# Mamba-2 mixer and mixture of experts on 8 cores: expert weights in two places with the tiles interleaved, and weighted rows added to the output by an accumulating scatter

## The chip, the cores and the metric

The kernel runs on all 8 cores of one Trainium2 chip. Each core takes half of one of four sequences (1024 tokens of 2048) and works alone; the cores exchange nothing. The metric is the device time in microseconds of the slowest core. A core has TensorE (PE), VectorE (DVE), ScalarE (ACT), GpSimd (POOL) and SyncE (SP); data moves by DMA, whose transfers are issued by POOL or SP and share the core's 16 DMA engines.

## The reference

One layer: `x = x + mixer(layernorm(x))`, then `x = x + ffn(layernorm(x))`. The change lies in the second line alone:

```
scores = sigmoid(x @ router_w.T)                  # 16 experts
topk_idx = top_k(scores + e_bias, 4)              # 4 experts per token
topk_w = scores at topk_idx, divided by their sum
for each expert:                                  # gate_up 1536 x 2048, down 2048 x 768
    g, u = split(x @ gu_w.T)
    y = silu(g) * u @ d_w.T
    acc = acc + c[:, None] * y                    # c: the token's weight for this expert, or 0
out = acc + silu(x @ shared_gate.T) * (x @ shared_up.T) @ shared_down.T
```

A token thus goes to 4 of 16 experts, and its output is a weighted sum of 4 rows, the shared expert's row and the residual x.

## The kernel before

Three stages follow each other on a core: `mixer`, `out_proj_ln2` and `experts`. During the first two, POOL also issues 192 DMAs (`cast_rows`, line 83) that turn the gate and up weights of all experts from float32 to bfloat16 in `wg_scr`, in HBM. Their completion is counted in `d_cast`, one semaphore for each pair of experts.

`experts` begins with the shared expert: 8 tiles of 128 tokens (`gu_shared`, `dn_shared`) with the weights `wsh` at 72 KB from the start of the stage's memory. Beside it DVE picks the experts (`choose`), works out the weights (`weights`, into `ck`) and where each token's rows lie (`places`); then 32 calls of `one_hot` write two one-hot matrices for each, which PE multiplies (`tables`) into a table of which token sits in which place. DVE's `tables` and `slots` turn this into three lists of indices for indirect DMAs: `widx` (the rows of an expert's weights for each tile), `idxt` (the tokens to gather) and `idxy` (the rows to scatter to). The shared result with x added goes to `base_scr`.

The routed part has NT = 47 tiles of 128 places. Each expert fills as many tiles as it needs, one after the other, so 128 places of a tile belong to one expert; tiles left over are computed on whatever lies in memory. An expert's weights are 12 blocks of gate and up (three DMAs of 2.1 MB, bfloat16) and 6 blocks of down (six DMAs of 1.05 MB, read as float32 and written as bfloat16). They lie in one place, `wr`. For a tile that does not begin an expert, the entries of `widx` are out of bounds: the DMAs are issued and move nothing.

PE's order for tile x is: `gu(x)` in three groups j of 16 matmuls (line 1354), `dn(x - 1)` in four groups of 6 (line 1370), `x_transpose(x + 1)` of the gathered tokens `xg` (line 1341), `h_transpose` (line 1330). A `gu` group waits for its third of the weights (`d_g[j]`), `dn` for all six down blocks (`d_d`). ACT and DVE copy `pd` to `y` (lines 1428 and 1611), two quarters each.

POOL's queue is in order. For tile x it waits until group j of `gu(x - 1)` is done (`s_gu`) and then issues the gate and up fetch for x (line 1214), three times; waits until `dn(x - 2)` is done and issues the six down fetches for x - 1 (line 1229); gathers the tokens of tile x + 1 (line 1237); and scatters `y` of tile x - 2 to `y_scr` (line 1245), a plain indirect write of 1.05 MB in full tiles. `xg` and `y` have three buffers.

After tile 46, SP loads from `y_scr` the four rows of each token (`yk`, 8 DMAs of 4.2 MB, line 1182), DVE multiplies each by its weight in `ck` and adds it to the base rows `bt` (line 1642, 32 instructions), which SP had loaded again from `base_scr` (line 1168), and SP stores the output (line 1176).

Of the kernel before, what the change touches and what calls it, by code (L numbers as in the profile page):

```python
# [51 lines left out]
NCK = 402  # L52
# [5 lines left out]
def _route_consts():  # L58
# [11 lines left out]
    c[:, 401] = np.arange(128) + 1  # L70
    return c
# [7 lines left out]
def cast_rows(gpsimd, din, wg_scr, d_cast, first, last):  # L79

    for q in range(first, last):
        e, k = q // 12, q % 12
        gpsimd.dma_start(out=wg_scr[k // 4][e * 128:(e + 1) * 128, 2048 * (k % 4):2048 * (k % 4) + 2048],  # L83
                         in_=din["wex"][q * 128:(q + 1) * 128, :]).then_inc(d_cast[e // 2], 16)
# [963 lines left out]
def experts(nc, ctx, din, x2_scr, xl_scr, wg_scr, y_scr, base_scr, out_hbm, g_xln2f, A0, d_cast,  # L1048
            cid, cones, cltri, crt):

# [8 lines left out]
    wr = at("wr", [128, 18, 2048], BF16, offset=A0)  # L1059
    wsh = at("wsh", [128, 18, 2048], BF16, offset=A0 + 72 * K)  # L1060

    Gm = at("Gm", [128, 8, 16, 16], BF16, offset=A0 + 48 * K)
    Em = at("Em", [128, 8, 16, 16], BF16, offset=A0 + 52 * K)
    lxe = at("lxe", [128, 48, 16], F32, offset=A0 + 59 * K)
    e16 = at("e16", [128, 16, 16], F32, offset=A0 + 62 * K)
    wk = at("wk", [128, 8, 16], F32, offset=A0 + 63 * K)
    pos = at("pos", [128, 8, 16], F32, offset=A0 + 63 * K + 512)
    ohl = at("ohl", [128, 32, 128], BF16, offset=A0 + 64 * K)
    ohr = at("ohr", [128, 32, 96], BF16, offset=A0 + 48 * K)
    tabs = at("tabs", [128, 96], F32, offset=A0 + 54 * K)  # L1070
    tabz = at("tabz", [128, 48], F32, offset=A0 + 54 * K + 384)
    tabk = at("tabk", [128, 48], F32, offset=A0 + 54 * K + 576)
    tabn = at("tabn", [128, 2, 48], I32, offset=A0 + 54 * K + 768)
    posi = at("posi", [128, 4, 8], I32, offset=A0 + 55 * K + 128)
    tili = at("tili", [128, 4, 8], I32, offset=A0 + 55 * K + 256)
    tilf = at("tilf", [128, 4, 8], F32, offset=A0 + 55 * K + 384)
    lanf = at("lanf", [128, 4, 8], F32, offset=A0 + 55 * K + 512)
    posk = at("posk", [128, 4, 8], F32, offset=A0 + 55 * K + 640)

    xg = [at(f"xg{i}", [128, D], BF16, offset=A0 + (144 + 4 * i) * K) for i in range(3)]  # L1080
# [704 lines left out]
```

## Time and profile before

| | us |
|---|---|
| median of 3 runs | 3185.28 (3166.03 to 3188.03) |
| the profiled execution | 3178.9 |
| its span on core 2, the slowest | 3177.3 |
| spans of the other cores | 3105.6 to 3159.7 |
| PE busy in the span | 2323.0 (73%) |
| POOL busy | 982.6 (31%) |

On core 2 the experts stage is read as four stretches: the shared expert (to about 1902 us), the routed tiles (first `gu` matmul at 1905.25 us, last `dn` group begun at 3047.24 us), and the final sum (3058 us to the end). The page gives shares over the whole span, so a stage is read from the stretches and from the timeline, and the order of the waits from the chain that ended last.

### The profile page before, as it was taken

The page shows a single profiled execution, that of the slowest core. Times are in us where ns is not written, and L with a number is a line of the kernel's source. Part 1 is how long each engine was busy: PE and PEld are TensorE (multiplying, and loading weights), DVE is VectorE, ACT ScalarE, POOL GpSimd, SP SyncE. Part 2 cuts the span into 40 slices and gives each one's busy share as a digit, 9 for nine tenths or more (in the row PEclk, how much of TensorE's full clock was granted, in tenths as well). Part 3 has the DMA queues.
Part 4 walks back from the last instruction along what each step waited for, and adds up shares of the span by engine and source line. Part 5 has one row for each costly group of instructions (what it writes and reads, how often), then busy time and mean ns, then how long its engine had stood idle before and what let it go on. Part 6 is the DMA issues. An engine that isn't in the chain of part 4 may idle for free. (4 is left out here: it accounts for less than half of the span.)

```text
span 3177.3 us, 35025 instructions; the slowest of 8 cores (3105.6 to 3177.3 us)
## 1 busy us (share of the span) xinstructions
PE 2323.0 (73%) x12306; PEld 1094.9 (34%) x12306; DVE 1084.6 (34%) x2199; ACT 614.7 (19%) x871; POOL 982.6 (31%) x1084
## 2 busy tenths in 40 slices
PE   3789898898888897159773888776776777578830
PEld 1334444344434443024331344333333333233410
DVE  5536555555555566102122341111111111011137
ACT  1333322332233233000001011111111111111200
POOL 1014433343343333201001003443444444445510
PEclk9889999999999998579886899898988898899965
DMA  6379999999999999899998556666867676883059
GB/s 169 103 112 159 159 152 153 153 154 157 156 154 153 155 156 147 130 196 149 143 191 198 167 180 224 170 174 176 267 167 199 180 240 170 199 258 87 1 157 371
DMA packets 174152, 539.11 MB, mean 170 GB/s; under 512 B 61216, under 2 KB 77856, under 8 KB 155552
## 3 DMA queue, kind: packets, MB, share of 16 engines
q0 software_dynamic: 133040, 363.61, 62.5%
q1 hardware_dynamic: 40944, 173.27, 18.4%
q8 instruction: 104, 1.70, 0.2%
q14 instruction: 64, 0.52, 0.1%
HBM read 1075.16 MB, written 188.22 MB: 398 GB/s over the span
## 5 line engine op out<-in xcount | busy, mean ns | idle before, releaser
L376 PE MATMUL pin<-xln,wb 128*128 128x512 bf16 (+1 forms) x3248 | 788.5, 399 | 123.6 <-DMA wb<-w1b 105.0
L1354 PE MATMUL pg<-wr,xT 128*128 128x512 bf16 x2256 | 519.5, 390 | 116.0 <-DMA wr<-wg_scr,widx 76.8
L376 PEld LDWEIGHTS pin<-xln,wb 128*128 128x128 bf16 (+1 forms) x3248 | 322.3, 102 | 525.8 <-issue 205.3
L1370 PE MATMUL pd<-wr,hT 128*128 128x512 bf16 x1128 | 284.0, 411 | 178.7 <-DMA wr<-wdx,widx 163.9
L1229 POOL DMA_INDIRECT wr<-wdx,widx x276 | 273.0, 989 | 405.6 <-PE pd L1370 318.5
L1354 PEld LDWEIGHTS pg<-wr,xT 128*128 128x128 bf16 x2256 | 220.5, 100 | 400.1 <-issue 163.1
L1454 DVE TENSOR_TENSOR h<-sg,pg 128x256 bf16<-128x256 bf16 x165 | 69.2, 421 | 725.3 <-ACT sg L1404 517.1
L1370 PEld LDWEIGHTS pd<-wr,hT 128*128 128x128 bf16 x1128 | 115.2, 104 | 342.2 <-issue 239.4
L340 POOL TENSOR_TENSOR acc<-acc,gsq 128x1024 f32<-128x1024 f32 x32 | 75.2, 2349 | 505.0 <-ACT gsq L658 505.0
L1214 POOL DMA_INDIRECT wr<-wg_scr,widx x138 | 138.0, 1000 | 227.0 <-PE pg L1354 138.2
L1404 ACT ACTIVATE sg<-pg 128x256 bf16<-128x256 f32 x165 | 63.2, 383 | 703.4 <-PE pg L1354 402.9
L988 PE MATMUL pm<-g_xln2f,ynb 128*128 128x512 bf16 x512 | 120.4, 399 | 97.9 <-DMA g_xln2f<-w2t 97.9
L815 DVE TENSOR_SCALAR acsB<-acsB,acsT 128x128 f32<-128x128 f32 x512 | 179.3, 471 | 10.9 <-DMA acsB<-acs_scr 10.9
L1611 DVE COPY y<-pd 128x512 f32<-128x512 f32 x94 | 64.9, 690 | 321.9 <-PE pd L1370 317.8
L384 PE MATMUL pc<-xr,dg 128*128 128x512 bf16 x528 | 140.5, 389 | 29.2 <-ACT xc L585 29.1
L988 PE MATMUL pm<-w2b,ynb 128*128 128x512 bf16 x512 | 122.0, 402 | 23.0 <-DMA w2b<-w2t 23.0
L585 ACT ACTIVATE xc<-pc,cvb 128x512 bf16<-128x512 f32 x132 | 90.7, 687 | 216.5 <-PE pc L384 216.1
L83 POOL DMA_DIRECT2D wg_scr<-wex x192 | 100.3, 548 | 101.3 <-PE pm L988 100.9
L1017 DVE SCALAR_TENSOR_TENSOR x2sb<-pm,g_rs,xres 128x512 f32<-128x512 f32 x32 | 24.0, 750 | 282.5 <-PE pm L988 250.7
L1428 ACT ACTIVATE y<-pd 128x512 f32<-128x512 f32 x94 | 56.0, 596 | 287.6 <-PE pd L1370 286.9
L988 PEld LDWEIGHTS pm<-g_xln2f,ynb 128*128 128x128 bf16 x512 | 51.6, 102 | 166.2 <-issue 111.5
L1300 PE MATMUL pg<-wsh,g_xln2f 128*128 128x512 bf16 x384 | 91.2, 400 | 23.7 <-DMA wsh<-wsx 23.7
(201 smaller groups left out, 2394.5 us busy)
## 6 DMA issues: line engine op xcount, KB each, us to landing
wg_scr<-wex POOLq DMA_DIRECT2D x192, 512.0 KB, 45.5
wb<-w1b POOLq DMA_DIRECT2D x67, 512.0 KB, 30.4
acsB<-acs_scr SPq DMA_DIRECT2D x64, 512.0 KB, 19.9
yk<-y_scr SPq DMA_DIRECT2D x8, 4096.0 KB, 29.0
xt<-xall SPq DMA_DIRECT2D x16, 1024.0 KB, 4.9
eacB<-eac_scr SPq DMA_DIRECT2D x64, 256.0 KB, 11.9
wsh<-wsx POOLq DMA_DIRECT2D x18, 512.0 KB, 42.4
yn_scr<-g SPq DMA_DIRECT2D x32, 256.0 KB, 11.2
```

The costliest lines, as they stand in the source:

```text
L83: gpsimd.dma_start(out=wg_scr[k // 4][e * 128:(e + 1) * 128, 2048 * (k % 4):2048 * (k % 4) + 2048], in_=din["wex"][q * 128:(q + 1) * 128, ...
L340: gpsimd.tensor_add(acc[:, :], acc[:, :], gsq[:, :]).then_inc(s_acc, 1)
L376: mm = tensor.matmul(pin[gq % 2][0:m, 0:n], wb[q % 4][:, kc * m:(kc + 1) * m], xln[:, kc, t0:t0 + n], start=(kc == 0), stop=(kc == KC - 1))
L384: mm = tensor.matmul(pc[:, :], dg[slot][:, tap, :], raw[:, ts * 512 + tap:ts * 512 + tap + 512], start=(tap == 0), stop=(tap == 3))
L585: scalar.activation(dst, pc[:, :], AF.Silu, bias=cvb[:, tile:tile + 1]).then_inc(s_cs, 1)
L815: op = vector.tensor_scalar(acsB[h % 4][:, c, :], acsB[h % 4][:, c, :], acsT[:, c, h:h + 1], 0.0, op0=ALU.subtract, op1=ALU.min)
L988: mm = tensor.matmul(pm[g % 4][:, :], ynb[:, kc, tt * 128:(tt + 1) * 128], w2[og % 2][:, kc, :], start=(kc == 0), stop=(kc == 31))
L1214: gpsimd.indirect_dma_start(out=block(j), out_offset=None, in_=wg_scr[j][0:256 * (pair + 1), :], in_offset=bass.IndirectOffsetOnAxis(ap=wi ...
L1229: gpsimd.indirect_dma_start(out=wr[:, 12 + k, :], out_offset=None, in_=din[f"wdx{k}"][:, :], in_offset=bass.IndirectOffsetOnAxis(ap=widx[: ...
L1300: mm = tensor.matmul(pg[j][:, :], xlT[:, kc, tt * 128:(tt + 1) * 128], wf[:, c0:c0 + 512], start=(kc == 0), stop=(kc == KC - 1))
L1354: mm = tensor.matmul(pg[j][:, :], xT[x % 2][:, kc, :], wf[:, c0:c0 + 512], start=(kc == 0), stop=(kc == KC - 1))
L1370: mm = tensor.matmul(pd[d % 2][:, :], hT[x % 2][:, kc, :], wr[:, 12 + kc, db * 512:(db + 1) * 512], start=(kc == 0), stop=(kc == 5))
```

## The change

Weights: `wr` becomes two places, `wr[0]` at 0 and `wr[1]` at 72 KB (where `wsh` was, and still is until the shared expert is done). The order in which the tiles are computed becomes a list of slots: slot s uses `wr[s % 2]`; even slots take tiles 0 to 23 in turn, odd slots tiles 24 to 46 (`HALF` = 24). `by_slot` and `by_tile` write the lists of indices in this order. Tile 24 always fetches its expert's weights, also where it does not begin an expert (`ncut`). The fetches for slot x + 2 are issued as `gu(x)`'s groups end, those of down for slot x + 1 after `dn(x - 1)`. `xg` has four buffers.

Result: the weights of the tokens come through the same table product, as three bfloat16 pieces (`ckp`), so `one_hot` writes 144 more columns and the table is 240 wide instead of 96. The list `wsl` holds one weight for each place, and the copies of `pd` to `y` multiply by it. The shared result goes straight to `out`, which has 128 rows more, and each tile's rows are added there by an indirect DMA with `compute_op=ALU.add`, issued when the one before it has landed. Places without a token add to the 128 extra rows (in the tiles left over too). `base_scr`, `y_scr`, `bt`, `yk` and the final sum go. The first fetch waits for all 192 casts.

```diff
-                sync.wait_ge(s_dn, 32)
-                for tt in range(8):
-                    sync.dma_start(out=bt[tt][:, :], in_=base_scr[tt * 128:(tt + 1) * 128, :]
-                                   ).then_inc(d_bt, 16)
-                sync.wait_ge(s_dn, 4 * (8 + NT))
...
-                    sync.dma_start(out=yk[tt % 3][:, :, :],
-                                   in_=y_scr[tt * 512:(tt + 1) * 512, :].rearrange("(p k) d -> p k d", k=4)
-                                   ).then_inc(d_last[tt % 3], 16)
...
                 def scatter(x):
                     gpsimd.wait_ge(s_evA, 2 * x + 2)
                     gpsimd.wait_ge(s_evD, 2 * x + 2)
+
+                    if x == 0:
+                        gpsimd.wait_ge(d_b[0], 64)
+                        gpsimd.wait_ge(d_b[1], 80)
+                    else:
+                        gpsimd.wait_ge(d_y[(x - 1) % 3], 16 * ((x - 1) // 3 + 1))
                     gpsimd.indirect_dma_start(
-                        out=y_scr[:, :], out_offset=bass.IndirectOffsetOnAxis(ap=idxy[:, x:x + 1], axis=0),
-                        in_=y[x % 3][:, :], in_offset=None,
-                        bounds_check=r_row, oob_is_err=False).then_inc(d_y[x % 3], 16)
-
-
-                gpsimd.wait_ge(d_cast[0], 16 * 24)
-                for j in range(3):
-                    gpsimd.dma_start(out=block(j), in_=wg_scr[j][0:128, :]).then_inc(d_g[j], 16)
+                        out=out_hbm[:, :], out_offset=bass.IndirectOffsetOnAxis(ap=idxy[:, x:x + 1], axis=0),
+                        in_=y[x % 3][:, :], in_offset=None, bounds_check=r_row, oob_is_err=True,
+                        compute_op=ALU.add).then_inc(d_y[x % 3], 16)
+
+
+                gpsimd.wait_ge(d_cast, 16 * 12 * NE)
+                for j in range(2):
+                    gpsimd.dma_start(out=block(0, j), in_=wg_scr[j][0:128, :]).then_inc(d_g[0][j], 16)
                 gpsimd.wait_ge(s_tab, 1)
                 gpsimd.wait_ge(s_idx, 1)
+                gpsimd.dma_start(out=block(0, 2), in_=wg_scr[2][0:128, :]).then_inc(d_g[0][2], 16)
...
+                gpsimd.wait_ge(s_gu, 22)
+                fetch(1, 0)
                 gpsimd.wait_ge(s_gu, 24)
                 for x in range(3):
                     gather(x)
-                for x in range(1, NT + 2):
-                    if x < NT:
-                        fetch_gu(x)
-                    if 1 <= x - 1 < NT:
-                        fetch_dn(x - 1)
-                    if 3 <= x + 1 < NT:
-                        gather(x + 1)
-                    if 0 <= x - 2 < NT:
-                        scatter(x - 2)
+                for j in range(1, 3):
+                    fetch(1, j)
+                gpsimd.wait_ge(s_dn, 32)
+                fetch_dn(1)
+                for x in range(NT + 1):
+                    if x + 3 < NT:
+                        gather(x + 3)
+                    if x + 2 < NT:
+                        for j in range(3):
+                            gpsimd.wait_ge(s_gu, 3 * (8 + x) + j + 1)
+                            fetch(x + 2, j)
+                    if 2 <= x + 1 < NT:
+                        gpsimd.wait_ge(s_dn, 4 * (8 + x))
+                        fetch_dn(x + 1)
+                    if x >= 1:
+                        scatter(x - 1)
...
+                    for i in range(3):
+                        vector.tensor_scalar(ohr[:, q, 96 + 48 * i:144 + 48 * i], crt[:, 0:48],
+                                             tilf[:, k, tt:tt + 1], ckp[:, i, q:q + 1],
+                                             op0=ALU.is_equal, op1=ALU.mult)
...
-                        vector.tensor_copy(y[x % 3][:, db * 512:(db + 1) * 512], pd[1][:, :]
-                                           ).then_inc(s_evD, 1)
+                        vector.tensor_scalar(y[x % 3][:, db * 512:(db + 1) * 512], pd[1][:, :],
+                                             wsl[:, x:x + 1], None, op0=ALU.mult).then_inc(s_evD, 1)
```

What stands in POOL's queue behind the shared weights before the change; `wr` is the one place of the weights:

```order
L1204 DMA wsh<-wsx 128x2048 x6
L1253 DMA wr<-wg_scr 128x8192 x3
L1257 DMA wr<-wdx 128x2048 x6
L1237 DMA xg_13432<-xl_scr,idxt 128x2048
L1237 DMA xg_13433<-xl_scr,idxt 128x2048
L1237 DMA xg_13434<-xl_scr,idxt 128x2048
L1214 DMA wr<-wg_scr,widx 128x8192 x6
L1229 DMA wr<-wdx,widx 128x2048 x6
L1237 DMA xg_13432<-xl_scr,idxt 128x2048
L1245 DMA y_scr<-y_13437,idxy 4096x2048
L1214 DMA wr<-wg_scr,widx 128x8192 x3
```

The same place after it; `wr_13413` is `wr[0]` and `wr_13414` is `wr[1]`:

```order
L1235 DMA wr_13413<-wg_scr 128x8192 x2
L1238 DMA wr_13413<-wg_scr 128x8192
L1240 DMA wr_13413<-wdx 128x2048 x6
L1198 DMA wr_13414<-wg_scr,widx 128x8192
L1213 DMA xg_13434<-xl_scr,idxt 128x2048
L1213 DMA xg_13435<-xl_scr,idxt 128x2048
L1213 DMA xg_13436<-xl_scr,idxt 128x2048
L1198 DMA wr_13414<-wg_scr,widx 128x8192 x2
L1205 DMA wr_13414<-wdx,widx 128x2048 x6
L1213 DMA xg_13437<-xl_scr,idxt 128x2048
L1198 DMA wr_13413<-wg_scr,widx 128x8192 x3
```

Two fetches of gate and up (2.1 MB each: the last third for slot 0, and the first third for slot 1) now stand between the index lists and the first gather. In the steady part of the routed tiles each turn of POOL's loop reads as follows after the change, with the semaphores for which a row waits:

```order
L1213 DMA xg_13435<-xl_scr,idxt 128x2048 [waits e_xt]
L1198 DMA wr_13413<-wg_scr,widx 128x8192 [waits e_gu] x3
L1205 DMA wr_13414<-wdx,widx 128x2048 [waits e_dn]
L1205 DMA wr_13414<-wdx,widx 128x2048 x5
L1227 DMA out<-y_13441,idxy 1152x2048 [waits e_evA,e_evD,e_dy0]
```

The gather moved from behind the weights to ahead of them, gate and up fetches go to one place and down fetches to the other, and the scatter also waits for the scatter before it (`e_dy0`). SP's queue ended before with this:

```order
L1176 DMA out<-bt_13443 128x2048
L1182 DMA yk_13449<-y_scr 128x8192
L1176 DMA out<-bt_13444 128x2048
L1176 DMA out<-bt_13445 128x2048
L1176 DMA out<-bt_13446 128x2048
L1176 DMA out<-bt_13447 128x2048
L1145 UNCONDITIONAL_BRANCH
```

and ends now with the stores of the shared result:

```order
L1161 DMA y_13440<-x_scr 128x2048
L1168 DMA out<-y_13441 128x2048
L1161 DMA y_13441<-x_scr 128x2048
L1168 DMA out<-y_13440 128x2048
L1168 DMA out<-y_13441 128x2048
L1172 DMA out<-y_13441 128x2048
L1153 UNCONDITIONAL_BRANCH
```

All that SP did after the last tile is gone from its queue.

## Rows read from the trace of the kernel before

**Rows 1.** The page: busy time, and PE and DMA in 40 slices.
```profile
PE 2323.0 (73%) x12306; PEld 1094.9 (34%) x12306; DVE 1084.6 (34%) x2199; ACT 614.7 (19%) x871; POOL 982.6 (31%) x1084
...
PE   3789898898888897159773888776776777578830
...
DMA  6379999999999999899998556666867676883059
```

**Rows 2.** Cores: span, mean granted clock (1 is 2.4 GHz).
```profile
core 2: 3177.3 us, clock 0.879
...
core 6: 3159.7 us, clock 0.876
```

**Rows 3.** Stretches of core 2: length, busy of each engine, granted clock, DMA share, GB/s.
```profile
1905.00:2890.00 985.00, 713.14 (x3645) 329.17 (x3646) 128.07 (x232) 156.91 (x271) 412.59 (x415) 0.90 0.73 200
2890.00:3053.00 163.00, 140.80 (x752) 66.77 (x751) 26.06 (x48) 31.47 (x56) 88.92 (x90) 0.97 0.08 17
3059.00:3173.00 114.00, 0.00 (x0) 0.00 (x0) 75.04 (x32) 0.00 (x0) 0.00 (x0) 0.50 0.96 359
```

**Rows 4.** Groups by line, 1905 to 3054 us: busy, mean ns, idle before and releasers.
```profile
L1354 PE MATMUL pg<-wr,xT 128*128 128x512 bf16 x2256 | 519.5, 390 | 116.0 <-DMA wr<-wg_scr,widx 76.8 <-DVE xT L1600 32.3 <-issue 5.7
L1370 PE MATMUL pd<-wr,hT 128*128 128x512 bf16 x1127 | 283.8, 411 | 178.7 <-DMA wr<-wdx,widx 163.9 <-ACT y L1428 14.0 <-DVE y L1611 0.8
```

**Rows 5.** Timeline of PE, two tiles left over: start, us, instructions, idle before.
```profile
2908.33 10.52 PE L1354 MATMUL pg<-wr,xT 128*128 128x512 bf16 x48 [0.89 <-DVE xT L1600]
...
2927.22 10.52 PE L1354 MATMUL pg<-wr,xT 128*128 128x512 bf16 x48 [0.89 <-DVE xT L1600]
```

**Rows 6.** Timeline of PE, a tile that begins an expert.
```profile
2687.24 6.37 PE L1354 MATMUL pg<-wr,xT 128*128 128x512 bf16 x16 [3.83 <-DMA wr<-wg_scr,widx]
...
2724.34 6.62 PE L1370 MATMUL pd<-wr,hT 128*128 128x512 bf16 x24 [12.92 <-DMA wr<-wdx,widx]
```

**Rows 7.** Timeline of POOL, the same tile's first gate-up and first down fetch.
```profile
2659.78 1.02 POOL L1214 DMA_INDIRECT wr<-wg_scr,widx  x1 [0.30 <-issue]
...
2699.55 0.99 POOL L1229 DMA_INDIRECT wr<-wdx,widx  x1 [4.21 <-PE pd L1370]
```

**Rows 8.** Stretches within that tile: gate and up in flight, then down.
```profile
2661.00:2687.00 26.00, 16.65 (x80) 7.19 (x77) 3.25 (x6) 3.96 (x7) 11.94 (x12) 0.85 1.01 333
...
2713.00:2724.00 11.00, 0.00 (x0) 0.00 (x0) 0.42 (x1) 0.00 (x0) 0.99 (x1) 0.67 1.05 172
```

**Rows 9.** The chain that ended last, its end: start, us, what.
```profile
3047.24 7.32 PE pd L1370 x24
...
3056.13 2.10 DMA y_scr<-y,idxy
...
3058.73 29.11 DMA yk<-y_scr
...
3170.84 2.35 DVE bt L1642
```

**Rows 10.** Timeline, all engines, from the index lists to the first routed matmul.
```profile
1874.26 3.18 POOL L1257 DMA_DIRECT2D wr<-wdx  x6 [172.31 <-DVE idxy L1571]
...
1902.06 1.86 PE L1341 MATMUL px<-g_idbf,xg 128*128 128x128 bf16 x16 [8.76 <-DMA xg<-xl_scr,idxt]
...
1905.25 13.44 PE L1354 MATMUL pg<-wr,xT 128*128 128x512 bf16 x48 [1.32 <-DVE xT L1600]
```

**Rows 11.** Timeline of DVE, one-hot matrices of two shared tiles, and what follows.
```profile
1811.09 0.29 DVE L1538 TENSOR_SCALAR ohl<-g_rt,lanf 128x128 bf16<-128x128 f32 x1
...
1815.61 1.08 DVE L1454 TENSOR_TENSOR h<-sg,pg 128x256 bf16<-128x256 bf16 x3
...
1825.44 0.41 DVE L1454 TENSOR_TENSOR h<-sg,pg 128x256 bf16<-128x256 bf16 x1
1828.07 0.42 DVE L1454 TENSOR_TENSOR h<-sg,pg 128x256 bf16<-128x256 bf16 x1 [2.23 <-ACT sg L1404]
```

**Rows 12.** The casts to `wg_scr`: duration ns, first and last start.
```profile
L83 POOL DMA_DIRECT2D wg_scr<-wex x192: 515/554/594, 179.4 to 1537.4; - x192
```

More of the change, by code:

```diff
@@ L1076, in experts @@
[L1076 to L1080, printed above, removed]
-    xT = [at(f"xT{i}", [128, KC, 128], BF16, offset=A0 + (156 + 4 * i) * K) for i in range(2)]
-    y = [at(f"y{i}", [128, D], F32, offset=A0 + (176 + 8 * i if i < 2 else 164) * K) for i in range(3)]
-    bt = [at(f"bt{i}", [128, D], F32, offset=A0 + (72 + 8 * i) * K) for i in range(8)]
@@ L1085, in experts @@
-    yk = [at(f"yk{i}", [128, 4, D], F32, offset=A0 + (32 * i if i < 2 else 140) * K) for i in range(3)]
+    wr = [at(f"wr{i}", [128, 18, 2048], BF16, offset=A0 + 72 * K * i) for i in range(2)]
+    wsh = wr[1]
+    lxe = at("lxe", [128, 48, 16], F32, offset=A0 + 32 * K)
+    e16 = at("e16", [128, 16, 16], F32, offset=A0 + 35 * K)
+    wk = at("wk", [128, 8, 16], F32, offset=A0 + 36 * K)
+    pos = at("pos", [128, 8, 16], F32, offset=A0 + 36 * K + 512)
+    o = A0 + 37 * K
+    tabs = at("tabs", [128, 240], F32, offset=o)
@@ new lines, in experts @@
+    ckr = at("ckr", [128, 32], F32, offset=o + 2496)
+    ohl = at("ohl", [128, 32, 128], BF16, offset=A0 + 40 * K)
+    ohr = at("ohr", [128, 32, 240], BF16, offset=A0 + 48 * K)
+    Gm = at("Gm", [128, 8, 16, 16], BF16, offset=A0 + 64 * K)
+    Em = at("Em", [128, 8, 16, 16], BF16, offset=A0 + 68 * K)
+    xg = [at(f"xg{i}", [128, D], BF16, offset=A0 + (144 + 4 * i) * K) for i in range(4)]
+    xT = [at(f"xT{i}", [128, KC, 128], BF16, offset=A0 + (160 + 4 * i) * K) for i in range(2)]
+    y = [at(f"y{i}", [128, D], F32, offset=A0 + (176 + 8 * i if i < 2 else 168) * K) for i in range(3)]
@@ L1220, in fetch_gu @@
[L1220 to L1227 removed]
+                        out=block(s, j), out_offset=None, in_=wg_scr[j][:, :],
+                        in_offset=bass.IndirectOffsetOnAxis(ap=widx[:, s:s + 1], axis=0),
@@ L1495, in weights @@
                         vector.wait_ge(s_v.h, m)
+                    rest = ck[:, :, :].rearrange("p k t -> p (k t)")
+                    for i in range(2):
+                        m = s_v.up(vector.tensor_copy(ckb[:, i, :], rest))
+                        vector.wait_ge(s_v.h, m)
+                        m = s_v.up(vector.tensor_copy(ckp[:, i, :], ckb[:, i, :]))
+                        vector.wait_ge(s_v.h, m)
+                        less = (ckr, ckp[:, 2, :])[i]
+                        m = s_v.up(vector.tensor_sub(less[:, :] if i == 0 else less, rest, ckp[:, i, :]))
+                        vector.wait_ge(s_v.h, m)
+                        rest = ckr[:, :]
                 def places():
@@ L1697, in build @@
     d_glob = E(nc.semaphore("d_glob"))
-    d_cast = [E(nc.semaphore(f"d_cast{i}")) for i in range(NE // 2)]
+    d_cast = E(nc.semaphore("d_cast"))
     A0 = (nc.sbuf_base + 63) // 64 * 64
@@ L1782 @@
         b, h = core // 2, core % 2
-        out[b, h * TOK:(h + 1) * TOK, :] = res.results[core]["out"]
+        out[b, h * TOK:(h + 1) * TOK, :] = res.results[core]["out"][0:TOK]
     return out
```

186 lines of the change are left out of this document (76 added, 110 removed).

## The prediction

> **What bounds the kernel now.** I read the cores first: core 2 ends last, with a span of 3177.3 us; core 6 has 3159.7 [rows 2]. The page's slices then show PE at 7 or 8 tenths in the routed tiles while DMA is at 5 to 8 tenths: neither is full [rows 1]. So I read that stage by stretches. From 1905 to 2890 us PE is busy 713 of 985 us and DMA has a share of 0.73; from 2890 to 3053 us PE works almost without a gap and DMA moves nothing (0.08): these are tiles left over, about eight. From 3059 us on no matmul runs; DMA is at 0.96 and DVE adds up [rows 3].
>
> Two tiles left over start 18.9 us apart (2908.33 and 2927.22) [rows 5]. That is what a tile costs PE when it waits for no weights, and 47 of them make 888 us. The routed stage took from 1905.25 [rows 10] to 3054.6 (3047.24 + 7.32) [rows 9], or 1149 us. Of the 261 us of difference the groups by line name 76.8 (gate and up) and 163.9 (down) as waits for weights, 241 in all [rows 4]; the other 20 are restarts: the 24 matmuls after a long wait take 6.62 to 7.3 us instead of about 5.3, at a granted clock of 0.67 [rows 6, 8, 9].
>
> One load shows how these waits arise. Its first fetch goes out at 2659.78 and its last third lets `gu` go at 2687.24, so `gu` waited 3.83 us for that third; the down blocks are asked for only at 2699.55, after the `dn` before, and `dn` starts at 2724.34 after 12.92 us of waiting [rows 6, 7]. In between the DMA engines stood still. While they work they are full (share 1.01 and 1.05): gate and up land at 333 GB/s, down at 172 GB/s of bfloat16, which is 344 GB/s of the float32 that is read [rows 8]. **The price of the queue is thus 3.0 us per MB read**, and an expert (12.58 MB) costs 37.7 us. As a test on the whole stretch: 15 loads (565), 39 gathers of 0.52 MB (61) and 4096 scattered rows of 8 KB (33.6 MB, 101) make 727 us, and 0.73 of 985 is 719 [rows 3].
>
> The end is the last term. The last scatter goes out at 3056.13, the first `yk` load at 3058.73, the last sum ends at 3173.2 [rows 9], and the store fills the rest: 118.6 us after 3058.7, bound by DMA at 359 GB/s [rows 3].
>
> **The change part by part,** for core 2.
>
> Start of the stage, +21.6. DVE writes three more one-hot pieces per call, 24 per shared tile. Eight calls of three instructions take 4.5 us now (1811.09 to 1815.61), so the three extra double that [rows 11]. In the tile of `places` DVE is already late (three products in a row follow at once), so +4.5 there. In the tiles after it the slack is 2.2 us ahead of the second product, and PE needs the products only in its next tile, so nothing; ahead of DVE's `tables` I take +3, and +1.5 for the 240-wide table and the four new instructions of `tables`. Sum 9. If that slack is not there, each of three tiles adds up to 4.5. Then the first gather stands behind 4.2 MB more (see the order above): 4.2 x 3.0 = 12.6. Now it lands at 1902.06, behind six down blocks issued at 1874.26 [rows 10], so the queue sets this start already. `gu(0)` then starts at 1926.9. Waiting for all casts costs nothing: the last was issued at 1537.4 [rows 12].
>
> The first 32 slots. A full stretch now holds two streams of loads. 39 used tiles with 16 experts give a load every 2.5 tiles; tiles 0 to 15 and 24 to 39 share these slots, so about 6 + 7 = 13 loads (the first excepted, tile 24 forced). A fetch has almost two tiles (2 x 18.9 - 3.5 = 34 us) to land in, against less than one before, and can run beside the other place's tile. So PE's waits shrink to what the queue cannot deliver: 13 x 37.7 = 490 us of loads, 32 x 0.52 x 3.0 = 50 of gathers, and 32 scatters. Their price is the unknown. **Below:** a plain write, 1.05 x 3.0 = 3.1 us. **Above:** source read, old rows read and result written one after the other, 9.4 us. I take two passes, 6.3 us, since an add must read twice as much as a copy and the price above goes by what is read: 201 us. Sum 741, more than PE's 32 x 18.9 = 605: **this part becomes bound by the DMA queue.** I let the idle that is left in the queue and the fetch already counted at the start cancel.
>
> A rule of the Trainium skill bears on that choice. Collectives: The Full Stack, section "The bandwidth ceiling: the fold count and why AG ≠ RS ≠ AR", says that an add in the DMA path is slower than a copy because it needs two source reads, at a measured ratio of 1.93. No row here shows an accumulating DMA; by the rule the sum is the one below, and by the plain write of this kernel it would be 106 us less.
>
> The last 15 slots. About 3 loads are left (113 us), with 15 scatters (95) below PE's 15 x 18.9 = 283.5. PE sets the pace; each load alone (37.7 and a scatter or two, against 34) still costs some 5 us: +15. The scatters of the tiles left over, which before moved nothing, hide here, and the eight reloads of `bt` (8.4 MB) that competed at the start are gone; I count no gain for them.
>
> Copies of `pd` with a factor work on the same 512 columns as now; ACT's two make PE wait 14.0 us in all [rows 4], and a tenth on top is about 2, left out. The final sum goes: after the last `dn`, a copy (0.7) and two scatters in a row (12.6), so 13.
>
> Sum: 1926.9 + 741 + 283.5 + 15 + 13 = 2979.4 against 3177.3, so -198. The profiled execution took 3178.9, which gives 2981; the median of the three runs is 6.4 higher, and I take half of that: **2985 us.** Core 6 could end as late as core 2: it was only 17.6 shorter [rows 2].
>
> **The rivals.**
> A, the forecast, 0.50, with 2945 to 3025 for itself (price of the queue 5% either way, 37 us).
> B, the add costs like a copy, 0.15: 32 x 3.1 less and 6 less at the end, 2880. For it: the engines move 359 GB/s in the final sum [rows 3], so the old rows' read might fit beside. Against: the queue is full when it works.
> C, the add costs three passes, 0.15: +100 in the first part, +20 in the rest: 3105.
> E, the change does not do what it says, 0.12: two loads meet in neighbouring slots and PE waits as long as now, 1149 us for the stage; only the final sum is gained. 1926.9 + 1149 + 13 = 3089, to 3125 with the repeated load of a core that has one: 3095. For it: the queue is in order, and starts of experts do not come evenly. Against: DMA stood still for a quarter of the stretch [rows 3].
> D, the other side, 0.08: the accumulating scatters chain. Each waits in POOL's queue for the one before, and behind it wait the gather and all fetches of the next slot, for which PE waits. At four passes (12.6 us) the first part is 943 us, the last 15 slots 315 with some 25 of stalls, the end 26: 3236 + 6, about 3240. It decides from about 11.8 us per scatter on.
>
> **How the numbers follow.** The range 2880 to 3110 holds B to C with E; outside lie D and the edges of B and C. A measurement of this kernel tells about 1% (32 us) from no change. Faster by over 1% (below 3153): A, B, C, E and none of D, less a little of C and E that might run further: 0.90. Within 1%: 0.03. Slower: 0.07.
>
> **What would show each step.** No `yk` and no DVE sum behind the last `dn`, and under 20 us after it (a wait for the last scatter). A DMA share of 0.9 or more over the first 600 to 750 us of the routed tiles and a fall after it: if PE's waits for weights stay near 241 us while the share stays near 0.73, it is E. The pitch of tiles in the last third 18.9 us. The bytes and engine time of the `out` scatters tell A from B and C; POOL waiting on its own scatter for many us per slot is D. The first routed matmul about 20 us later in its stage. Wrong altogether if the stage grows at an unchanged share.

## The result and the profile after

| | us, median (lowest to highest) | ratio to the kernel before |
|---|---|---|
| before | 3181.28 (3166.03 to 3188.03) | |
| after | 3041.72 (3020.39 to 3072.02) | 0.9545, 95% interval 0.9476 to 0.9614 |

The change makes the kernel 4.6% faster, 140 us; 198 were forecast for core 2 of the profiled execution, and 200 for the median. In some executions the cores of one die are granted a lower clock than the others (0.79 to 0.87 in the routed stage, against 0.90 or more); the ratios leave most such executions out, but not three of `again` and one of `plain_write`, and the stages below leave out every such core.

The cores of the profiled execution after the change (span, mean granted clock):

```profile
core 0: 3045.5 us, clock 0.888
core 1: 3031.0 us, clock 0.892
core 2: 3009.8 us, clock 0.899
core 3: 2987.5 us, clock 0.900
core 4: 2979.0 us, clock 0.898
core 5: 2916.8 us, clock 0.907
core 6: 2988.7 us, clock 0.893
core 7: 2926.1 us, clock 0.904
```

Core 2, on which the prediction is worked out and which ended last before [rows 2], is now 36 us ahead of core 0. The dies have come apart: before, their medians were 3123.9 and 3138.8, now 3020.4 and 2952.6. The page of core 0 after the change:

```profile
PE 2339.5 (77%) x12306; PEld 1098.0 (36%) x12306; DVE 1033.7 (34%) x2272; ACT 618.9 (20%) x871; POOL 1011.4 (33%) x1084
...
PE   3879988889888889617877399686866868588886
...
DMA  6479999999999999999999845999799988968748
```

Against [rows 1] the routed tiles show DMA at 9 tenths where 5 to 8 stood, and the last slices show PE at work where the final sum had it at 0. The stretches, in the columns of [rows 3]: first the 32 slots and then the last 15 of core 2, after it the same two of core 0 and of core 5:

```profile
1935.00:2690.00 755.00, 575.79 (x2928) 270.11 (x2984) 107.67 (x190) 134.44 (x222) 355.99 (x339) 0.91 0.93 214
2690.00:2994.00 304.00, 265.19 (x1390) 125.70 (x1416) 50.94 (x90) 62.98 (x107) 165.33 (x156) 0.98 0.66 134
```

```profile
1931.00:2712.00 781.00, 586.96 (x2986) 268.70 (x2985) 106.57 (x190) 131.82 (x222) 355.20 (x339) 0.89 0.92 210
2712.00:3026.00 314.00, 270.81 (x1416) 126.00 (x1415) 50.09 (x90) 61.44 (x106) 164.56 (x156) 0.97 0.69 150
```

```profile
1886.00:2608.00 722.00, 566.86 (x2985) 267.31 (x2986) 109.07 (x190) 135.09 (x222) 354.03 (x337) 0.92 0.94 219
2608.00:2900.00 292.00, 263.83 (x1416) 126.36 (x1416) 51.92 (x90) 64.23 (x107) 166.16 (x158) 0.98 0.76 153
```

The stage takes 1015 us on core 5, 1060 on core 2 and 1096 on core 0. The cores do not all have the same work: four of them move 9.44 MB more, as the bytes of core 0 and of core 2 show.

```profile
DMA packets 170840, 514.98 MB, mean 169 GB/s; under 512 B 57776, under 2 KB 74416, under 8 KB 152880
```

```profile
DMA packets 170840, 505.54 MB, mean 168 GB/s; under 512 B 58928, under 2 KB 75568, under 8 KB 153264
```

9.44 MB is what one expert's weights fill (6.3 MB of gate and up, 3.15 MB of down): on cores 0, 1, 4 and 6 tile 24 does not begin an expert, and the two places make them load its weights a second time. Cores 2, 3, 5 and 7 move 505.54 MB. Before the change, and in `add_only` below with its one place, all eight move the same. The DMA share of the first part is 0.92 to 0.94 on all three. The groups by line over the stage, core 0, then core 5:

```profile
L1347 PE MATMUL pg<-wr,xT 128*128 128x512 bf16 x2256 | 503.0, 382 | 61.6 <-DVE xT L1617 37.0 <-issue 13.1 <-DMA wr<-wg_scr,widx 8.7
L1363 PE MATMUL pd<-wr,hT 128*128 128x512 bf16 x1128 | 304.1, 424 | 176.3 <-DMA wr<-wdx,widx 94.1 <-ACT y L1421 59.8 <-issue 22.0
```

```profile
L1347 PE MATMUL pg<-wr,xT 128*128 128x512 bf16 x2256 | 503.3, 382 | 71.7 <-DVE xT L1617 39.2 <-DMA wr<-wg_scr,widx 29.6 <-DVE h L1447 2.5
L1363 PE MATMUL pd<-wr,hT 128*128 128x512 bf16 x1126 | 276.1, 406 | 112.3 <-DMA wr<-wdx,widx 110.8 <-ACT hT L1403 1.3
```

The waits for weights were 241 us on core 2 [rows 4]. They are now 83 there, 103 on core 0 and 140 on core 5. Core 0 waits 59.8 us for ACT's copies of `pd` instead and core 2 63, core 5 never does. The same moment of a tile shows where this wait arises, core 0 first, then core 5 (timeline: start, us, instruction, idle before):

```profile
2156.28 10.52 PE L1347 MATMUL pg<-wr,xT 128*128 128x512 bf16 x48 [0.89 <-DVE xT L1617]
2161.96 0.38 ACT L1397 ACTIVATE sg<-pg 128x256 bf16<-128x256 f32 x1 [5.47 <-remote]
2166.64 2.46 PE L1363 MATMUL pd<-wr,hT 128*128 128x512 bf16 x9
...
2169.61 0.66 ACT L1397 ACTIVATE sg<-pg 128x256 bf16<-128x256 f32 x2 [7.26 <-remote]
...
2170.15 0.69 ACT L1421 ACTIVATE y<-pd,wsl 128x512 f32<-128x512 f32 x1
2170.99 2.32 PE L1363 MATMUL pd<-wr,hT 128*128 128x512 bf16 x10 [0.74 <-ACT y L1421]
```

```profile
2142.26 10.52 PE L1347 MATMUL pg<-wr,xT 128*128 128x512 bf16 x48 [0.89 <-DVE xT L1617]
2146.03 0.39 ACT L1397 ACTIVATE sg<-pg 128x256 bf16<-128x256 f32 x1 [3.56 <-PE pg L1347]
...
2152.62 5.34 PE L1363 MATMUL pd<-wr,hT 128*128 128x512 bf16 x24
2152.93 0.39 ACT L1397 ACTIVATE sg<-pg 128x256 bf16<-128x256 f32 x1 [3.07 <-PE pg L1347]
```

On core 5 the third SiLU begins 0.31 us after PE has gone over from the gate-up groups to the down groups. On core 0 two SiLUs are still owed then and begin 2.97 us after it, and PE runs into the copy behind them. "remote" is the profile's word for a release that it finds on no engine of the core. The experiments come back to it as *late signals*.

The end of core 0, from the chain that ended last, has POOL's last two scatters:

```profile
3003.79 20.11 DMA out<-y,idxy
...
3024.70 8.71 DMA out<-y,idxy
```

Nothing else stands behind the last `dn` (3019.20 + 7.44): 19 us instead of the 123 of the final sum on core 2 before.

### The profile page after: what moved, and what is told of

Its sections match the earlier page's. It is cut to its first block and busy times, and to the rows that moved or that the text cites. A ratio compares the mean times of both kernels' runs of the same rounds, so it can differ in the third digit from the quotient of the medians.

```text
span 3045.5 us, 35022 instructions; the slowest of 8 cores (2916.8 to 3045.5 us)
## 1 busy us (share of the span) xinstructions
PE 2339.5 (77%) x12306; PEld 1098.0 (36%) x12306; DVE 1033.7 (34%) x2272; ACT 618.9 (20%) x871; POOL 1011.4 (33%) x1084
## 5 line engine op out<-in xcount | busy, mean ns | idle before, releaser
L1347 PE MATMUL pg<-wr,xT 128*128 128x512 bf16 x2256 | 503.0, 382 | 61.6 <-DVE xT L1617 37.0
L1363 PE MATMUL pd<-wr,hT 128*128 128x512 bf16 x1128 | 304.1, 424 | 176.3 <-DMA wr<-wdx,widx 94.1
L1628 DVE TENSOR_SCALAR y<-pd,wsl 128x512 f32<-128x512 f32 x94 | 70.4, 749 | 245.3 <-PE pd L1363 236.3
L1227 POOL DMA_INDIRECT out<-y,idxy x47 | 76.1, 1619 | 231.7 <-DMA out<-y,idxy 220.0
L1293 PE MATMUL pg<-wr,g_xln2f 128*128 128x512 bf16 x384 | 97.8, 421 | 21.2 <-DMA wr<-wsx 21.2
```

Source lines behind the costliest of these rows:

```text
L1293: mm = tensor.matmul(pg[j][:, :], xlT[:, kc, tt * 128:(tt + 1) * 128], wf[:, c0:c0 + 512], start=(kc == 0), stop=(kc == KC - 1))
L1347: mm = tensor.matmul(pg[j][:, :], xT[x % 2][:, kc, :], wf[:, c0:c0 + 512], start=(kc == 0), stop=(kc == KC - 1))
L1363: mm = tensor.matmul(pd[d % 2][:, :], hT[x % 2][:, kc, :], wr[x % 2][:, 12 + kc, db * 512:(db + 1) * 512], start=(kc == 0), stop=(kc == 5))
```

## The experiments

Three theories. **Q:** two places take PE's waits away until the DMA queues are full; what the adding scatters cost is queue time. **W:** POOL waits for its own scatter before, and the fetches behind that wait are late. **E:** the stage does not follow the queues. The runs were made on four other chips: two groups of four kernels, one of three, and `decouple_2` alone, each with the kernel before (medians 3239.78, 3218.16, 3237.32 and 3223.03 us). So ratios are compared, and microseconds only within a group. "Stage" is the time from the first `gu` to the end of the last `dn`, "queue time" its length times its DMA share, both as the range over a run's cores.

### The change taken apart

`again` is the changed kernel on another chip.

> The changed kernel unchanged, as the base for the runs beside it. In its first profile the four cores 0 to 3 needed 1065 to 1112 us from the first routed matmul to the end of the last scatter's issue, the cores 4 to 7 only 1017 to 1038, and only on cores 0 to 3 did ScalarE wait for TensorE's groups beyond the end of their matmuls (releaser given as remote, 233 to 473 us in all). If that belongs to the kernel on these cores it shows again: cores 0 to 3 at least 30 us longer in that stage. If it was a disturbance of one run, the two halves agree within 20 us here and the time is nearer to 3000 us. Ratio to before either way 0.94 to 0.96.

Measured: 0.9539 (0.9457 to 0.9621), 3090.61 us. Neither of the two expected pictures came: here it is cores 4 to 7 that have the late signals, so they do not belong to cores 0 to 3, and the time is not nearer to 3000 us.

`plain_write` takes the addition out of the scatter. The output lacks the sums: each row keeps only the last value written.

```diff
-                        bounds_check=r_row, oob_is_err=True,
-                        compute_op=ALU.add).then_inc(d_y[x % 3], 16)
+                        bounds_check=r_row, oob_is_err=True
+                        ).then_inc(d_y[x % 3], 16)
```

> The scatter writes instead of adding (compute_op taken out; same rows, same waits), so the output holds only one expert's row per token: this leaves the adding out. Theory Q (the routed stage is bound by the DMA queue, and an adding scatter costs it about 6 us where a writing one costs 3): 32 slots with 2.5 to 3 us less each, 60 to 100 us shorter than the changed kernel, and a DMA share per slot that falls by as much. Theory W (what holds the stage up is POOL's wait for its own scatter to land): the wait stays since the scatter still stands behind the fetches in the queue; under 25 us shorter.

Measured: 0.9304 (0.9228 to 0.9379), 3003.35 us, 87 less than `again`. On the six cores whose stages can be compared (0, 1 and 4 to 7) the mean stage falls by as much, from 1055 to 972 us. The stage of core 1, `again` first, then `plain_write`:

```profile
1988.00:3040.00 1052.00, 850.50 (x4402) 397.70 (x4402) 161.29 (x281) 199.17 (x328) 520.23 (x494) 0.92 0.91 201
```

```profile
1986.00:2933.00 947.00, 814.52 (x4396) 390.40 (x4396) 161.25 (x281) 198.48 (x327) 492.33 (x494) 0.96 0.81 224
```

Queue time falls from 957 to 767 us here, and over the eight cores from a mean of 933 to 761. That is 172 us for 47 scatters, or 3.7 us of queue time for each. The packets of the trace tell where it goes. A scatter is 128 packets of 8 KB over 16 engines. In the routed stage such a packet takes 0.713 us on average when it adds (`again`, all cores) and 0.322 us when it writes (`plain_write`), so an adding scatter works for 5.7 us and a plain one for 2.6. These 3.1 us more make some 140 us of the 172. The other 30 are the other transfers, which take longer beside the adding scatters (16 KB packets 0.794 us against 0.753, 4 KB packets 0.366 against 0.350). What an adding scatter costs the queues is thus 2.6 + 3.7 = 6.3 us. The 6.8 of the expectations adds the 3.7 to the prediction's estimate of 3.1 for a plain write. POOL's issue costs more too, in the groups by line of `plain_write` and of the changed kernel:

```profile
L1227 POOL DMA_INDIRECT out<-y,idxy x47 | 48.7, 1036 | 197.4 <-DMA out<-y,idxy 174.7 <-ACT y L1421 14.0 <-issue 8.7
```

```profile
L1227 POOL DMA_INDIRECT out<-y,idxy x47 | 76.1, 1619 | 231.7 <-DMA out<-y,idxy 220.0
```

`two_places_only` has the two places and the order of slots, but the plain scatter to `y_scr`, `base_scr` and the final sum of before.

```diff
-                        out=out_hbm[:, :], out_offset=bass.IndirectOffsetOnAxis(ap=idxy[:, x:x + 1], axis=0),
-                        in_=y[x % 3][:, :], in_offset=None, bounds_check=r_row, oob_is_err=True,
-                        compute_op=ALU.add).then_inc(d_y[x % 3], 16)
+                        out=y_scr[:, :], out_offset=bass.IndirectOffsetOnAxis(ap=idxy[:, x:x + 1], axis=0),
+                        in_=y[x % 3][:, :], in_offset=None,
+                        bounds_check=r_row, oob_is_err=False).then_inc(d_y[x % 3], 16)
```

> The weights in two places with interleaved slots, but the results scattered plainly to y_scr and summed at the end as before (bt loaded only then, since its memory now holds weights, 8.4 MB or 25 us more in the end). Theory Q: queue work in the stage 16 loads x 37.7 + 61 of gathers + 101 of scatters = 765 us, so the stage becomes 930 to 970 us (before 1104 to 1154), the end 119 + 25: about 3050 to 3090 us. Theory W: without the wait for the scatter before it the stage falls to PE's own 840 to 890 us: about 2990. Theory E of the prediction (loads of the two places meet, no gain): stage over 1080.

Measured: 0.9514 (0.9435 to 0.9592), 3088.36 us: as fast as the whole change. The stretch of core 0 from the first `gu` to the last `dn`:

```profile
1946.00:2896.00 950.00, 816.17 (x4402) 391.89 (x4402) 155.76 (x281) 190.69 (x328) 493.06 (x494) 0.95 0.79 207
```

`add_only` has the adding scatter and no final sum, but one place for the weights and the order of before.

```diff
-    wr = [at(f"wr{i}", [128, 18, 2048], BF16, offset=A0 + 72 * K * i) for i in range(2)]
+    wr = [at("wr0", [128, 18, 2048], BF16, offset=A0)] * 2
```

> The adding scatter and the weighted copies, but the weights in one place and the tiles in the old order. Gains the final sum (about 104 us). Theory Q: the queue has slack here (share 0.73), but the fetch that a tile waits for stands behind a scatter that is 3 us longer and has dummy rows: 15 loads x 3 to 6 us = 45 to 90 us given back, so 3110 to 3150 us. Theory W: with fetches that must land within one tile, each wait of POOL for its scatter delays the next down fetch; more than 100 us given back, no faster than before (3180 or more).

Measured: 0.9897 (0.9856 to 0.9939), 3208.12 us. Core 3's groups of PE over the stage:

```profile
L1341 PE MATMUL pg<-wr,xT 128*128 128x512 bf16 x2256 | 547.8, 405 | 170.8 <-DMA wr<-wg_scr,widx 137.4 <-DVE xT L1609 28.1 <-DVE h L1441 5.0
L1357 PE MATMUL pd<-wr,hT 128*128 128x512 bf16 x1128 | 286.3, 416 | 167.1 <-DMA wr<-wdx,widx 166.8 <-DVE y L1620 0.2
```

With one place PE waits 304 us for weights, where the same core waited 224 before, and over the eight cores 292 against 215. The matmuls take longer too, 834 us on this core against 809 before, at a granted clock of 0.87 to 0.89 where the stage had 0.90 to 0.92. The time is outside what Q gave (3110 to 3150) and inside what W gave (3180 or more). But the profile names no wait of POOL for its own scatter in this run, so what W says is not what happened. That the loads land later because an adding scatter takes queue time beside them fits, but no run isolates it. The parts side by side, each on the chip of its group:

| | stage | queue time | behind the last `dn` |
|---|---|---|---|
| before (first chip) | 1099 to 1149 | 683 to 724 | 122 to 134 |
| add_only | 1188 to 1229 | 869 to 898 | 13 |
| two_places_only | 917 to 980 | 692 to 750 | 144 to 162 |
| again | 1046 to 1070 | 912 to 957 | 16 to 22 |
| plain_write | 942 to 995 | 737 to 783 | 9 to 10 |

So the two places alone bring the stage down by some 170 us (in means, and against the first chip, on which the kernel before is 58 us faster than here). The adding scatter takes some 110 of that back to save 130 behind the last `dn`, where `two_places_only` also reloads `bt`. The shared tiles grow by 12 to 16 us in the mean besides (234 us against 246 to 250), less than the cores of one run differ. The two halves of the change, worth 4.9% and 1.0% alone, make 4.6% together. E is out. Q holds for `plain_write` and `two_places_only` and missed `add_only`.

### What of the adding scatter can be saved

`skip` leaves out the places without a token: their index now lies past the bound.

```diff
-                r_row = gpsimd.to_reg(TOK + 127)
+                r_row = gpsimd.to_reg(TOK - 1)
...
-                        in_=y[x % 3][:, :], in_offset=None, bounds_check=r_row, oob_is_err=True,
+                        in_=y[x % 3][:, :], in_offset=None, bounds_check=r_row, oob_is_err=False,
```

> The changed kernel, but the scatter leaves out the places of a tile that hold no token (their index now lies past the bound), where the changed kernel adds rows of zeros to 128 spare rows. A core has 47 x 128 = 6016 places and 4096 routed rows, so 32% of the scattered rows go. Theory Q (the DMA queues bound the first two thirds of the routed stage; plain_write showed that an adding scatter takes about 3.6 us of them more than a plain one, so some 6.8 us): the stage loses 0.32 x 47 x 6.8 = 102 us of queue work, of which the share that showed in plain_write (87 of 170 us) gives 35 to 60 us: about 0.985 of the changed kernel. Theory W (the wait for the scatter before sets the pace): the landing hardly shortens, since each scatter still has to go out and be answered; under 20 us. Theory E (the stage does not follow the queues at all): within 0.5%.

Measured: 0.9454 (0.9389 to 0.9519), 3026.43 us. Against the 0.9539 and 0.9545 of the changed kernel this is 0.9% less, where 1.5% were expected, and the intervals overlap. Against `private_wait` below, which does all of the changed kernel's work on this chip, it is 52 us less, within the 35 to 60 of Q. Mean queue time is 829 us against 926 there: 97 less where 102 were worked out, or 6.5 us for each of the 15 scatters' worth of rows. The price of the scatter is thus measured twice, and about half of the queue time shows in the kernel's, as in `plain_write`.

`skip_start` also changes POOL's order at the start of the routed tiles:

```diff
-                gpsimd.wait_ge(s_gu, 22)
-                fetch(1, 0)
                 gpsimd.wait_ge(s_gu, 24)
                 for x in range(3):
                     gather(x)
-                for j in range(1, 3):
+                for j in range(3):
                     fetch(1, j)
+                for k in range(6):
+                    gpsimd.dma_start(out=wr[0][:, 12 + k, :], in_=din[f"wdx{k}"][0:128, :]).then_inc(d_d[0], 16)
```

> skip, and the start of the routed stage in the order of need: the first three gathers go out as soon as the shared gate-up matmuls are done, ahead of the gate-up blocks of slot 1, and the down blocks of slot 0 (3.1 MB) behind those. The first routed matmul should come 20 to 30 us earlier in its stage. Theory Q: the same bytes have to pass before the last fetch of a new expert, so most of that comes back as waits in the next slots; 0 to 12 us shorter than skip. The rival (the start is paid in full, as the prediction's term of 21.6 us has it): 20 us or more shorter than skip.

Measured: 0.9415 (0.9348 to 0.9482), 3013.52 us, 13 less than `skip`, one more than Q gave and inside the intervals of both. PE on core 5, the first routed matmul of `skip`, then of `skip_start` and its next load:

```profile
1883.96 5.50 PE L1306 MATMUL pd<-wr,hT 128*128 128x512 bf16 x24 [1.21 <-ACT hT L1403]
1909.40 1.86 PE L1334 MATMUL px<-g_idbf,xg 128*128 128x128 bf16 x16 [19.95 <-DMA xg<-xl_scr,idxt]
1912.42 12.55 PE L1347 MATMUL pg<-wr,xT 128*128 128x512 bf16 x48 [1.15 <-DVE xT L1617]
```

```profile
1909.59 5.50 PE L1304 MATMUL pd<-wr,hT 128*128 128x512 bf16 x24 [1.21 <-ACT hT L1401]
...
1917.14 10.52 PE L1345 MATMUL pg<-wr,xT 128*128 128x512 bf16 x48 [1.16 <-DVE xT L1615]
...
1942.25 5.96 PE L1345 MATMUL pg<-wr,xT 128*128 128x512 bf16 x16 [5.47 <-DMA wr<-wg_scr,widx]
```

The wait of 20 us is gone, and the next slot waits 5.47 us within its groups. Over all cores the time from the last shared gate-up matmul to the first `gu` shrinks from 34 to 43 us to 15, and the stage grows by 20 to 44: the two together take between 1 us less and 24 us more than in `skip`. In the profiled executions a start paid earlier thus comes back while the queues are the bound, as Q says.

### The wait of a scatter for the one before

`private` lets scatter x add into one of three tensors in turn, with no wait for an earlier scatter. The sum of the three is left out.

```diff
-                    else:
-                        gpsimd.wait_ge(d_y[(x - 1) % 3], 16 * ((x - 1) // 3 + 1))
                     gpsimd.indirect_dma_start(
-                        out=out_hbm[:, :], out_offset=bass.IndirectOffsetOnAxis(ap=idxy[:, x:x + 1], axis=0),
+                        out=o3[x % 3][:, :], out_offset=bass.IndirectOffsetOnAxis(ap=idxy[:, x:x + 1], axis=0),
```

> The changed kernel, but scatter x adds into one of three output tensors in turn and waits for no earlier scatter (three in turn suffice, since a y buffer is reused only after its own scatter). The sum of the three is left out, so the output lacks two thirds of the routed rows. Theory Q: the queues carry the same bytes, POOL's waits for DMA fall from 180-300 us to near nothing and the time stays within 15 us of the changed kernel. Theory W: the chain of scatters is what delays the fetches behind it on POOL, so 50 us or more shorter.

`private_wait` is the same with the wait kept.

> private with the wait for the scatter before kept: only the target differs from the changed kernel. Q and W: the same as the changed kernel, within 10 us. If adding to the same rows of memory again and again had a cost of its own, this would be shorter than the changed kernel by over 20 us.

Measured: 0.9508 (0.9462 to 0.9555) and 3049.29 us; 0.9563 (0.9496 to 0.9629) and 3077.97 us. The scatters of core 4 in the groups by line, `private` first:

```profile
L1225 POOL DMA_INDIRECT o<-y,idxy x31 | 50.2, 1620 | 21.1 <-DVE y L1626 11.9 <-issue 8.2 <-PE pg L1345 0.9
```

```profile
L1227 POOL DMA_INDIRECT o<-y,idxy x31 | 50.2, 1619 | 203.9 <-DMA o<-y,idxy 108.8 <-DMA out<-y,idxy 90.6 <-issue 3.4
```

POOL's 190 to 300 us of waiting per core for its own scatters are worth 29 us of the kernel, by the medians, and the intervals overlap. On the cores without late signals the stage changes little: core 4 has 1034 us in both, core 6 1040 and 1039, cores 5 and 7 gain 15 and 22. The four others gain 6 to 43. The end is 2 to 8 us shorter. So W is a minor term, under 1%, between what Q (15 us) and W (50) said. The target makes no difference that shows: 0.9563 against 0.9539 and 0.9545.

### The late signals

`decouple` takes the first copy of `y` ahead of the next tile's third SiLU on ACT, and likewise on DVE with the product.

```diff
                     if x < NT:
-                        silu(8 + x)
+                        silu(8 + x, (0, 1))
                     if x >= 1:
-                        y_ev(x - 1)
+                        y_ev(x - 1, (0,))
+                    if x < NT:
+                        silu(8 + x, (2,))
+                    if x >= 1:
+                        y_ev(x - 1, (2,))
```

`again_3` is the changed kernel beside it, and `best` is `skip_start` with this edit.

> The changed kernel unchanged, as the yardstick for the two beside it on the same chip: 0.954 of the kernel before, as in the two runs so far (0.9545 and 0.9539), within 0.01.

> The changed kernel, but ACT takes the first copy of y (column block 0) ahead of the third SiLU of the next tile, and DVE the copy of column block 1 ahead of the third product, so a late third SiLU no longer delays the copies that the third and fourth down blocks on PE wait for. Theory L (on some cores ACT, DVE and POOL see PE's signals 2 to 6 us late, and PE then waits for the copies: 36 to 84 us in the routed stage there, nothing on the others): that wait falls below 15 us on the late cores, their stage gets 20 to 50 us shorter, the other cores stay within 10 us, and the kernel, whose slowest core is a late one, gets 15 to 40 us shorter. Rival (the late cores are longer because POOL issues its fetches late, and PE would only wait for the next load instead): the wait for the copies falls too, but the waits of the gate-up and down matmuls for DMA rise by as much and the time stays within 10 us.

> skip_start with the same edit of ACT's and DVE's order. Theory L: 15 to 40 us shorter than skip_start (ratio 0.9415 to the kernel before), so 0.930 to 0.937. Rival: within 10 us of it, 0.938 to 0.944.

Measured: `again_3` 0.9431 (0.9367 to 0.9494), `decouple` 0.9524 (0.9465 to 0.9583), `best` 0.9406 (0.9342 to 0.9471). `again_3` is lower than the changed kernel was twice before, just outside what was expected; so a difference of 1% between chips can't be put down to an edit. Beside it on the same chip `decouple` is no faster (0.9% longer, with intervals that overlap), and `best` is only 0.3% shorter, in the range of the rival. `decouple` was run once more:

> decouple once more, since its first profile fell on cores with a lowered clock. Theory L (the late copies hold the late cores back): the wait of the down matmuls for ACT's copies below 20 us on the cores with late signals, against 36 to 69 us in the changed kernel, their stage 1030 to 1065 us, and a ratio to the kernel before of 0.935 to 0.947. Rival (the late cores lose elsewhere, and the copies were only where it showed): that wait falls too, but the stage of those cores stays at 1050 to 1110 us, the wait for DMA or for other signals rises instead, and the ratio is 0.948 to 0.958.

Measured: 0.9513 (0.9402 to 0.9624). Core 1, one with late signals, over the stage:

```profile
L1363 PE MATMUL pd<-wr,hT 128*128 128x512 bf16 x1128 | 291.9, 416 | 173.8 <-DMA wr<-wdx,widx 102.9 <-ACT y L1421 65.1 <-issue 3.6
```

The ratio is where the rival had it, but what both sides expected of the wait missed: it stayed (37 to 67 us on cores 0 to 3 of that run, at most 0.4 on the others), and no time was gained. So it isn't the third SiLU in front of the copy that delays it. What the signals of a late core cost was not isolated. What is shown is an association, and it has to be read apart from the repeated load, which also makes a core's stage longer. The stages of the cores of one run (means, us; `skip`, where six cores are late, is left out, as are the profiles in which too few cores can be compared):

| run | repeated load, late | repeated load, others | no repeated load, late | no repeated load, others |
|---|---|---|---|---|
| after | 1102 | 1030 | 1064 | 1013 |
| two_places_only | 969 | 945 | 948 | 920 |
| again | 1067 | 1052 | 1047 | - |
| plain_write | 992 | 952 | 973 | 943 |
| private | 1055 | 1037 | 1045 | 1002 |
| private_wait | 1082 | 1037 | 1058 | 1021 |
| skip_start | 1085 | 1039 | 1059 | 1025 |
| decouple_2 | 1065 | 1038 | 1059 | 1020 |

Late cores have a stage longer by 15 to 72 us than cores with the same loads, and a repeated load goes with 6 to 38 us. In the kernel before the association is not clear: two of the late cores have 1099 and 1102 us, no more than any of the others (1102 to 1122), and two have 1144 and 1149.

## Why the prediction came out as it did

The direction, the mechanism and the full range hold. The median is 57 us over the forecast and 17 above the band that A gave itself (2945 to 3025). The profiled execution is 66 us over its forecast (3047 against 2981): 30 of them are terms of core 2's sum, 36 the choice of core.

**The sum for core 2,** 3009.8 where 2979.4 was forecast:

- The start: the first `gu` at 1934.5, forecast 1926.9. The shared tiles end 10.5 us later (forecast 9); the gap before the first routed matmul grew by 18.8, from 12.0 to 30.8 (forecast 12.6). But in `skip_start`, where this gap is gone, gap and stage together are no shorter: while the queues are full, what stands ahead of the gather is work that has to pass anyway. The prediction added this second term in full, and by these stages most of it should not have been added. The kernel was 13 us shorter in the median, by intervals that overlap.
- The first 32 slots: 755.5 us, forecast 741. Two errors cancel here, by luck. The queues worked 0.93 of it, 703 us, so their work was set 38 us too high; and they stood still for 53 us, where the prediction let the idle time cancel. By the sizes of the packets the work was about 428 us of loads where 490 were forecast, 168 of scatters (30 at 5.6) where 201 were, 89 of gathers (2.9 each) where 50 were, and 17 in packets of 4 bytes that the sum did not have. The price of 3.0 us per MB was thus too high for the loads, or there were fewer of them here, and too low for the gathers. The 6.3 us for a scatter is what one costs all told (`plain_write`).
- The last 15 slots: 304.4 us, forecast 298.5. The pitch between tiles without a wait for weights is 19 to 21 us on core 2 and 17.8 on core 5; 18.9 was forecast.
- The end: 15.4 us behind the last `dn`, forecast 13; two scatters in a row, of which the last takes 8.7 us from issue to landing on core 0, more than the 6.3 of its queue time.

**The choice of core is the step that failed.** The prediction worked from core 2, which ended last before, and named core 6 as the only other that might. After the change core 0 ends last, 60 us earlier than its own 3105.6 of before, while core 2 gained 167.5. Two things set it back.

- The repeated load. The prediction names it (tile 24 forced) and allows for "a core that has one" in rival E, but leaves it out of the forecast's sum. Core 0 has one and core 2 has none. On core 0 the queues work 931 us in the stage against 901, and its stage takes 36 us more (1096 against 1060); first `gu` and end cancel each other. Core 1 has a repeated load too and 1107 us. On the other die, which has no late signals, the cores with a repeated load (4 and 6) take 11 to 21 us more than those without. The record shows this from the bytes; no run takes the repeated load away alone.
- The late signals. Both core 0 and core 2 have them (waits for ACT's copies 16 to 60 us and 14 to 63), so they do not tell these two apart. They go with 50 to 72 us between cores of the two dies with the same loads. The prediction left the copies out at 2 us; core 5 shows 0.

**The rule of the skill.** By the packets an adding scatter takes 5.7 us and a plain one 2.6, a ratio of 2.2. In the Trainium skill, Collectives: The Full Stack, section "The bandwidth ceiling: the fold count and why AG ≠ RS ≠ AR", the measured ratio of the copy's bandwidth to the add's is 1.93. The trace agrees in kind and is some way above it in size.

**The rivals.** B (the add costs like a copy) and C (three passes, 9.4 us) are both refuted by the packets, 5.7 us against 2.6, and by the 3.7 us between `again` and `plain_write`. E is refuted by `two_places_only`. D's mechanism is there, POOL waits 178 to 302 us for its own scatters, but at 6.3 us per scatter it is below the 11.8 from which D would decide, and `private` puts it under 1%. What the prediction did not ask is whether one half of the change would do. It would: the final sum of 118 us was cheap for its bytes, since it moved them at 359 GB/s with nothing beside it [rows 3], while the adding scatters move theirs in a stage where the queues are the bound.

`skip_start` at 0.9415 and `best` at 0.9406 are the fastest that keep the whole computation. But the changed kernel itself had 0.9431 on the chip of `best`, inside the interval of each. The left-out places are a likely gain, by 97 us of queue time and 52 us against `private_wait`; the two other edits are not shown to be one.

## What to carry to other kernels

When PE's waits for weights are removed by a second buffer, ask first what the DMA queues then have to carry: work that leaves a separate phase for the overlapped one is free only up to their limit, and each half of such a change should be priced alone. Rows that carry nothing are the cheapest to drop from an adding scatter. Work the sum for each core that could end last, not for the one that ended last before: a change can give some cores work that others do not have, here an expert's weights loaded twice where the list of tiles is cut.

## What the runs showed of the hardware

- An indirect DMA that adds float32 rows of 8 KB in HBM takes 0.713 us of an engine per row where one that writes them takes 0.322 (`again`, `plain_write`). Per 1.05 MB the queues work 3.7 us more, part of it in the other transfers, and the issue holds POOL for 1619 ns instead of 1036.
- Rows that an index past the bound leaves out of an adding scatter save nearly all of their queue time: 32% of the rows, 97 of some 300 us (`skip` against `private_wait`).
- On some cores ACT starts late after PE has moved on (2.97 us in the tile shown, 0.31 on a core without), with a release that the profile calls remote: 277 to 489 us of ACT's waiting in the stage on cores 0 to 3 after the change and none on cores 4 to 7. Which cores these are differs between chips: 0 to 3 on the first, before and after the change, and 4 to 7 in the four runs of the first group; in `skip` cores 6 and 7 showed it beside 0 to 3. After the change their stages are 15 to 72 us longer than those of cores with the same loads. Its cause is open.
